# Slice-attention token mixer: the tensor engine's logits four tiles ahead instead of three

### Which function is being tuned?

```python
fx = (x @ W_fx.T + b_fx).reshape(B, N, H, P).transpose(0, 2, 1, 3)
xm = (x @ W_x.T + b_x).reshape(B, N, H, P).transpose(0, 2, 1, 3)
sw = jax.nn.softmax((xm @ W_slice.T + b_slice) / temp, axis=-1)   # 8 heads x 64 slices a token
snorm = sw.sum(2)
st = jnp.einsum('bhnc,bhng->bhgc', fx, sw) / (snorm + 1e-05)[..., None]
...                                       # a 64-step two-way state space block over st
out = jnp.einsum('bhgc,bhng->bhnc', ot, sw).transpose(0, 2, 1, 3).reshape(B, N, D_INNER)
return out @ out_w.T + out_b
```

### What was edited?

PE issues four logits ahead of the loop, in place of three, and inside the loop those of tile i + 4, in place of i + 3. The wait for the bank in `logits(i)`, on the subtraction of tile i - 4, stands as it was. The other engines' programs are the same.

```diff
             pe.wait_ge(S("att_pos"), NG)
-            for i in range(3):
+            for i in range(4):
                 logits(i)
...
                 if i == 7:
                     norm_tensor(pe, n, NG - 1, 5)
-                if i + 3 < NT:
-                    logits(i + 3)
+                if i + 4 < NT:
+                    logits(i + 4)
                 on_tile(pe, "s_sw", i)
```

### What does the profiler show before the change?

The page is one execution under the profiler, slowest core; times in us unless marked ns, Lnnn a source line. Parts: engine busy times, 40 slices in busy tenths (PEclk is TensorE's granted clock), DMA queues, the critical chain, the costliest instruction groups (busy, mean ns, idle before and its releaser), DMA issues.

```text
span 984.3 us, 15506 instructions
## 1 busy us (share of the span) xinstructions
PE 907.5 (92%) x5615; PEld 740.5 (75%) x5615; DVE 702.2 (71%) x1417; ACT 574.4 (58%) x969; POOL 194.2 (20%) x196
## 2 busy tenths in 40 slices
PE   5998999989989888887999999999999999997898
PEld 5998778869976555555667887778789999963567
DVE  3897699848977886863455677777547888987651
ACT  5786888648746443423017888888565688823230
POOL 3001132000012585542200122120000000036600
PEclk9999999979999998878999999999988999999989
DMA  9930243100000000001003111111000000013001
GB/s 195 213 62 1 102 161 107 44 1 1 1 2 1 1 1 1 1 3 42 1 1 113 65 65 65 64 65 56 1 1 1 1 2 1 2 27 141 1 1 44
DMA packets 29707, 40.75 MB, mean 41 GB/s; under 512 B 4704, under 2 KB 25840, under 8 KB 27312
## 3 DMA queue, kind: packets, MB, share of 16 engines
q1 hardware_dynamic: 21312, 31.38, 9.7%
q0 software_dynamic: 8320, 8.39, 5.2%
HBM read 46.97 MB, written 1.18 MB: 49 GB/s over the span
## 4 chain that ended last, share of the span: by engine, by line
PE 72%; DVE 11%; issue 6%; POOL 6%; ACT 3%; DMA 2%; POOLq 0%; SPq 0%; DVEq 0%; ACTq 0%
PE ps L731 25%; PE ps L457 22%; PE ps L1443 4%; PE ps L323 3%; DMA adjT<-in_adjT 2%; POOL big L1754 2%; PE ps L1682 1%; PE ps L428 1%; DVE h_parts L859 1%; PE ps L761 1%; PE ps L1085 1%; POOL big L1217 1%; PE ps L757 1%; DVE stats L273 1%; POOL big L1748 1%
## 5 line engine op out<-in xcount | busy, mean ns | idle before, releaser
L457 PE MATMUL ps<-G,big 128*128 128x129 f32 x2048 | 236.6, 276 | 3.9 <-DVE big L609 3.7
L457 PEld LDWEIGHTS ps<-G,big 128*128 128x128 f32 x2048 | 232.8, 193 | 5.4 <-DVE big L609 5.3
L609 DVE SCALAR_TENSOR_TENSOR big<-big,F,adjT 128x512 f32<-128x512 f32 x256 | 183.6, 747 | 34.1 <-PE ps L457 14.1
L521 ACT ACTIVATE big<-ps,KF 128x512 f32<-128x512 f32 x256 | 158.6, 699 | 25.8 <-DVE big L609 22.4
L731 PE MATMUL ps<-h_parts,w_parts 128*128 128x512 f32 x576 | 163.4, 393 | 3.4 <-DVE h_parts L859 3.4
L731 PE MATMUL ps<-hT_parts,w_parts 128*128 128x512 f32 x576 | 163.4, 394 | 0.0
L859 DVE TENSOR_TENSOR h_parts<-big,h_parts 128x1024 fp32r<-128x1024 f32 x96 | 124.7, 1299 | 49.6 <-ACT h_parts L801 49.5
L796 ACT ACTIVATE big<-ps,b_T 128x512 f32<-128x512 f32 x192 | 131.4, 687 | 38.6 <-PE ps L731 38.6
L731 PEld LDWEIGHTS ps<-h_parts,w_parts 128*128 128x128 f32 x576 | 106.5, 188 | 30.8 <-DVE h_parts L859 5.9
L731 PEld LDWEIGHTS ps<-hT_parts,w_parts 128*128 128x128 f32 x576 | 109.3, 191 | 23.1
L801 ACT CAST h_parts<-big 128x1024 fp32r<-128x1024 f32 x96 | 100.9, 1051 | 4.5 <-ACT big L796 0.3
(11 more groups left out here) (300 smaller groups left out, 1215.4 us busy)
## 6 DMA issues: line engine op xcount, KB each, us to landing
big<-comb_L SPq DMA_DIRECT2D x16, 1024.0 KB, 4.8
adjT<-in_adjT POOLq DMA_DIRECT2D x8, 1024.0 KB, 30.8
expert_in<-in_L_ffn_W SPq DMA_DIRECT2D x16, 256.0 KB, 5.0
adjT<-in_L_hyinT SPq DMA_DIRECT2D x1, 2336.0 KB, 10.0
expert_in<-in_L_ffn_W SPq DMA_DIRECT2D x16, 128.0 KB, 4.5
x<-in_x SPq DMA_DIRECT2D x4, 256.0 KB, 4.1
adjT<-in_L_hyoutT SPq DMA_DIRECT2D x1, 1024.0 KB, 4.9
out<-x SPq DMA_DIRECT2D x4, 256.0 KB, 2.3
```

The lines of the kernel that those rows point to most:

```text
L457: mm = pe.matmul(ps[:, b0 + i // 2, i % 2 * VC:(i % 2 + 1) * VC], PR[:, j % SLOTS, i * P:(i + 1) * P], G[:, sign, j, :], start=(j == 0 and ...
L521: act.activation(scaled[:, j % AHEAD, :], ps[:, 6 + k % 2, :], ACT.Identity, bias=0.0, scale=KF[:, sign, j:j + 1]).then_inc(S("scaled"), 1)
L609: dve.scalar_tensor_tensor(PR[:, j % SLOTS, :], scaled[:, j % AHEAD, :], F[:, sign, j:j + 1], adjT[:, j, c * 512:(c + 1) * 512], ALU.min i ...
```

### How fast was the old version?

| | |
|---|---|
| time, median of 3 runs | 982.5 us (979.52 to 982.83) |
| the profiled execution's own time | 986.15 us |
| its span | 984.3 us |
| PE busy | 907.5 us (92%) |
| DVE busy | 702.2 us (71%) |
| ACT busy | 574.4 us (58%) |
| POOL busy | 194.2 us (20%) |
| first logits of the token mixer | 868.1 us |
| last `s_sw` of the token mixer (L1748) | 922.2 us |

### What did the forecast say?

A loop over two tiles, 6.09 us, was taken to bound the sixteen tiles. Terms 1.1 + 3 x 1.35 - 0.7 - 1.0 gave about 3.4 us, stepping 3.1: 982.5 - 3.1 = 979.4 us, between 977.2 and 981.7.

### Did it help?

Run time stayed within half a per cent, down by 0.39%.

| | before | after |
|---|---|---|
| time, median of 22 runs each | 983.12 us | 979.28 us |
| ratio | | 0.9961 (0.9947 to 0.9975) |
| span of the profiled execution | 984.3 us | 977.5 us |
| first weights (POOL, L1748) start | 873.52 us | 873.16 us |
| last weights start | 922.18 us | 918.26 us |

The change made the kernel 3.84 us faster. The stretch from the first weights to the last lost 48.66 - 45.10 = 3.56 us. The two profiles differ by more, 6.8 us, and the rest of that is not in the stretch: it is looked at under the experiments. The fourth logits do not delay the first weights: from the first logits to the first weights both kernels take 5.39 us.

What follows compares the result with a forecast made beforehand.

Steps and rivals of the forecast that it cites:

- The loop over two tiles: Token mixer's sixteen tiles: weights, product, transposes, later logits, maxima and inverse back to weights, 6.09 us for two tiles, 3.05 each.
- What takes over: With logits one tile earlier, POOL's own two operations limit the pace, 2.37 us a tile; PE's work is about the same.
- The first half gives nothing: Up to tile 7: fourth logits (1.1 us) delay ACT's copy and exponential; some 0.7 us lost through the norm's fixed sequence.
- The stall at tile 12: PE at tile 8 waits for turned rows ACT copies at 902.36, about 1.3 us, of which 1 us reaches DVE.
- The strongest case against the change: Start delay and PE's wait for turned rows pass on in full, ACT's copies delayed: 984 us; no separate chance given.
- the late start: Fourth logits ahead of the first product put ACT's tile 0 copy and the exponential behind it 1.1 us later.
- The path to the end: After the last weights: the whole gain of 3.1 us reaches the end, since the serial stretch starts from them.
- The sum: Whole kernel: 1.1 + 3 x 1.35 - 0.7 - 1.0, about 3.4 us gained; stepping through the tiles gives 3.1.
- three pairs of tiles: Tile 8 to tile 13: each pair can give back 6.09 - 2 x 2.37 = 1.35 us.
- The step ahead of tile 8: The wait ahead of tile 8 gives back another 1.1 us or so.
- The lasting start loss: Some 0.7 us of the 1.1 us delay at the start lasts through the norm's fixed sequence to tile 7.

### Why was the prediction right in its time, and where its terms were off?

**The main cause, stated outright.** Each tile's weights (`s_sw`, which POOL writes at L1748) lead through PE's product and transposes to the logits of a later tile, and through DVE back to the weights of a tile further on. With the logits three tiles ahead that loop closed over two tiles and took 6.09 us, 3.05 us a tile, with PE busy only 5.02 of 6.10 us in tiles 9 to 11. With four ahead it closes over three tiles. The prediction put that at about 2.0 us a tile; no run shows this figure, since the loop is no longer what ends last: the weights start 2.37 us apart, and PE is busy 7.10 of 7.10 us. The stretch from the first weights to the last fell from 48.66 to 45.10 us, 3.56 us, against 3.84 us in the medians (983.12 to 979.28, ratio 0.9961, interval 0.9947 to 0.9975). With the logits only two tiles ahead, the first step took 6.10 us for one tile, and the kernel 1046.03 us, partly by a lower clock.

**The loop over two tiles: right.** The prediction read it from DVE's 1.48 us of idle time for logits. The chain of waits of the kernel before names POOL's addition into the running sum instead (29.4% of the stretch). With that addition left out, two tiles still took 6.09 us; the stretch was 4.09 us shorter, by the norm (2.06 us by tile 6) and the last three tiles (2.03 us), which the loop does not pace. By the Trainium skill, Perfetto Trace Analysis, "Identifying the Most-Contended Engine", one optimises first the engine with the highest occupancy. In 902 to 923 us of the kernel before that was POOL, 16.87 of 21 us, and taking its addition away did nothing for the pace of the loop, though it shortened the parts on either side. The Trainium skill, Perfetto Trace Analysis, "Optimization Strategy", says that the same gap repeated on the engine that should be full can mean too few buffers for the next tile. The repeated gap was here, ahead of every other product in the kernel before:

```profile
904.00 1.13 PE L1605 MATMUL ps<-big 128*128 128x512 f32 x2 [1.09 <-POOL big L1748]
...
910.10 1.13 PE L1605 MATMUL ps<-big 128*128 128x512 f32 x2 [1.08 <-POOL big L1748]
```

The cure needed no further buffer: the fourth PSUM bank was already there and is now used earlier.

**What takes over: right.** It was said that POOL's two operations a tile (2.37 us) would take over, and that PE's work back to back is about the same. The steps are 2.34 to 2.36 us where POOL sets them (tiles 6 to 9 and 13 to 15) and 2.37 where PE does (tiles 10 to 13, PE busy 7.10 of 7.10 us).

**The first half gives nothing: right, but its loss was mis-sized.** The fourth logits ahead of the first product delay ACT's exponential of the stage before, and the weights of tiles 2 and 3 came 0.92 us later. The prediction let 0.7 us of that last to tile 7; 0.08 us was left at tile 4 already and 0.09 at tile 7. Most of it was made up ahead of tile 4's weights, where DVE of the kernel before waited 0.56 us for logits and the new one does not:

```profile
885.61 0.69 DVE L1797 TENSOR_REDUCE s_max<-ps 128x8 f32<-128x512 f32 x1 [0.56 <-PE ps L1587]
```

With the logits four tiles ahead only from tile 5 on, the stretch took 45.02 us, the same gain.

**The stall at tile 12: right.** PE was to wait about 1.3 us for the turned rows of the last quarter of `x`, which the logits of tile 12 need and ACT copies at tile 7, and 1 us of that was to reach DVE. PE waited 1.16 us, and with ACT's copy put ahead of its copy of tile 7's weights the stretch was 0.96 us shorter (44.14 us, against 45.10 with the change alone). The strongest case against the change, 984 us, had the stall and the late start both pass on in full; the stall did, the late start did not.

**The path to the end: right.** All of the gain was to arrive at the end, since the serial stretch starts from the last weights. That stretch took 59.24 us after the change, and 59.24 us too in the one of three profiles of the kernel before in which the clock did not dip.

**The sum: right only because its errors cancel.** It counted three pairs of tiles at 1.35 us each, from tile 8 to tile 13. There are two, 8 to 10 and 10 to 12: behind tile 12 the maxima run out and the kernel before was at 2.36 us a tile already (7.08 us from 12 to 15 in both). That is 1.35 us too much. The step ahead of tile 8 was put at 1.1 us and gave 1.84 (4.19 to 2.35 us), 0.7 too little: all of the 1.80 us that POOL had waited ahead of those weights came back. The lasting start loss was 0.6 too large. With the stall at tile 12 as it shows in the steps (0.92 us: 5.64 us from tile 8 to 10, against 4.72 at POOL's pace), the measured terms add up: 1.84 + 1.37 + 1.36 - 0.92 - 0.09 = 3.56 us. The forecast itself used 3.1 us, from stepping through the tiles, and a start of 982.5 us. The medians moved by 3.84 us, 0.7 more, from 983.12 us, 0.6 more, so that 979.4 and 979.28 us lie so near each other is in part luck.

**What the profile pair would have misled into.** Its spans differ by 6.8 us. Of that 0.36 us lie ahead of the first weights, and 2.88 us behind the last weights, where PE was granted 0.54 and 0.50 of the full clock, so nearly all of the time 1.2 GHz, from 937 to 943 us in the first profile of the kernel before; a third profile of the same kernel has 59.24 us there, as the kernel after has. It is not shown to be an effect of the change.

### What carries over to other kernels?

Where several engines pass tiles round and none is full, look for the wait that repeats every n tiles, follow it round once, and count how many tiles the loop spans: lookahead divides the loop's length, until the next engine's work per tile takes over. Count also where the loop begins and ends in the run of tiles, since a first half held by other work and a last part without the loop's stage gain nothing. Then look for what the earlier issue now runs into, in program order, such as an operand that was ready just in time before.

### What did the runs show of the hardware that was not expected?

With the logits only two tiles ahead PE waited 3.46 to 3.88 us for the weights of each of the tiles 1 to 13, and behind the first such wait its granted clock fell to 0.50, 1.2 GHz; from there to tile 13 it went up and down, 0.69 in the mean. At half the clock the product took 2.07 us in place of 1.13, the transposes 1.06 in place of 0.60 and the logits 1.91 in place of 1.02, and the step rose from 6.10 us to about 8 us. The waits of the kernel before, none over 2.12 us, left the clock at 1.00 through all sixteen tiles. That agrees with the Trainium skill, TensorE: Matmul & The Clock Gate, "What's actually happening", by which the gate has two levels and follows how busy the engine has recently been. So a loop through PE that is too long can cost twice, by its length and by the clock.
